# Two buffers for the staged rows of routed tiles, requested one tile sooner, with loops unrolled by two, and three small changes

## What was changed

- The staged rows of a tile go to one of two buffers by the parity of the tile, each with its own semaphore; the rows of t + 3, not t + 2, are requested in the turn of t. SyncE requests the first three. The table has one more tile at its end.
- The routed loops of TensorE and ScalarE are unrolled by two, so that the parity is known when the program is built; odd tiles at either end are written out.
- VectorE takes the output of the routed tile t - 1 after the low part of the hidden values of t (before: ahead of it), and normalises t - 2 where the take was (before: t - 1 at the end).
- SyncE requests the shift rows of head 0 ahead of the v stack and of the stores of block 6.
- GpSimd splits the shared weights in pieces of 512 columns (before: 2048).
- The router computes the counts of loads for both buffers with a few more small operations.

```diff
--- before.py
+++ after.py
@@ -169,7 +169,7 @@
     GW = LINE + BAND
     COPIES = 32
     bias_d = scratch("bias_d", (HEADS, COPIES, GW), FP32)
-    sorted_x_d = scratch("sorted_x_d", ((ROUTED_TILES + 2) * P, XR), FP32)
+    sorted_x_d = scratch("sorted_x_d", ((ROUTED_TILES + 3) * P, XR), FP32)
     context_d = scratch("context_d", (BATCH, SEQ, EMBD), FP32)
 
     parts_d = scratch("parts_d", (EXPERTS, P, 2, 3 * WCOLS), FP32)
@@ -305,7 +305,7 @@
         tile_slot = sb("tile_slot", [P, ROUTED_TILES], INT32)
 
 
-        expert_end = sb("expert_end", [P, EXPERTS + 3], INT32)
+        expert_end = sb("expert_end", [P, EXPERTS + 6], INT32)
         recip = sb("recip", [P, KC])
         stats = sb("stats", [P, JB, 6])
         mean_var = [sb(f"mean_var{i}", [P, JB, 2]) for i in range(2)]
@@ -318,10 +318,12 @@
         c_rows, s_rows, o_rows = (pool_of(s_pre)(n, [P, EMBD]) for n in ("c_rows", "s_rows", "o_rows"))
         id_pair = pool_of(s_pre)("id_pair", [P, 2], INT32)
         ids = pool_of(s_pre)("ids", [P, 1 + ROUTED_TILES], INT32)
+        stage_late = pool_of(s_pre)("stage_late", [P, EMBD])
         s_pre.close()
         x1_t = [sa(f"x1_t{i}", [P, CB, BLK]) for i in range(2)]
         x_stage = sa("x_stage", [P, EMBD])
         xt_hi, xt_lo = (sa(n, [P, CB, P], FP32R) for n in ("xt_hi", "xt_lo"))
+        stages = (x_stage, stage_late)
         s_early = ExitStack()
         early = pool_of(s_early)
         x_res_early = early("x_res_early", [P, JB, EMBD])
@@ -387,7 +389,7 @@
         scattered = sem("scattered")
         w_loaded = [sem(f"w_loaded{m}") for m in range(3)]
         w_split = sem("w_split")
-        stage_loaded = sem("stage_loaded")
+        stage_loaded = [sem(f"stage_loaded{i}") for i in range(2)]
         f_xt_psum, f_xt_hi, f_xt_lo = sem("f_xt_psum"), sem("f_xt_hi"), sem("f_xt_lo")
         f1_done, gelu_done, hidden_done = sem("f1_done"), sem("gelu_done"), sem("hidden_done")
         ht_psum, ht_hi_done, ht_lo_done = sem("ht_psum"), sem("ht_hi_done"), sem("ht_lo_done")
@@ -560,10 +562,10 @@
             sp.wait_ge(far_stored, 4 * 16)
             sp.wait_ge(stacks_cleared, 2 * GROUPS * BATCH)
             load_qk(sp, 0, 0, stack_loaded[0])
+            sp.wait_ge(shift_stored, SHIFT_STORES // 2 * 16)
+            load_shift(0, 0)
             load_v(sp, 0, 0)
             store_qkv(NBLK - 2, 0)
-            sp.wait_ge(shift_stored, SHIFT_STORES // 2 * 16)
-            load_shift(0, 0)
             store_qkv(NBLK - 1, 1)
             store_bound(1)
             for stored in qk_stored:
@@ -645,15 +647,17 @@
                     sp.dma_start(by_group(context_d, a, g), context[g * VCOLS:(g + 1) * VCOLS, a * JB:(a + 1) * JB, :]).then_inc(context_stored, 16)
 
             def load_stage(t):
-                sp.wait_ge(f_xt_psum, t + 1)
-                sp.dma_start(x_stage[:, :], sorted_x_d[t * P:(t + 1) * P, 0:EMBD]).then_inc(stage_loaded, 16)
+                sp.dma_start(stages[t % 2][:, :], sorted_x_d[t * P:(t + 1) * P, 0:EMBD]).then_inc(stage_loaded[t % 2], 16)
 
             for a in range(NBLK - 1):
                 store_context(a)
             sp.wait_ge(zero_filled, 16)
             sp.wait_ge(scattered, TILES * 16)
             load_stage(0)
+            sp.wait_ge(f_xt_lo, TILES + 1)
             load_stage(1)
+            sp.wait_ge(f_xt_psum, 2)
+            load_stage(2)
             store_context(NBLK - 1)
             sp.dma_start(ids[:, 1:1 + ROUTED_TILES].bitcast(FP32), sorted_x_d[0:ROUTED_TILES * P, EMBD:EMBD + 1].rearrange("(t p) c -> p (t c)", p=P),
                          allow_slow_non_contiguous=True).then_inc(ids_loaded, 16)
@@ -735,8 +739,15 @@
             def split(index, slot, m):
                 raw, high = w_raw[slot][:, m, :], w_parts[:, slot, 0, m, :]
                 pool.wait_ge(w_loaded[m], 16 * (index + 1))
-                step(nc.gpsimd.tensor_tensor(high, raw, one_col[:, :].to_broadcast([P, WCOLS]), ALU.mult))
-                done = nc.gpsimd.tensor_tensor(w_parts[:, slot, 1, m, :], raw, high, ALU.subtract)
+                low = w_parts[:, slot, 1, m, :]
+                for at in range(0, WCOLS, BLK):
+                    cols = slice(at, at + BLK)
+                    step(nc.gpsimd.tensor_tensor(high[:, cols], raw[:, cols], one_col[:, :].to_broadcast([P, BLK]), ALU.mult))
+                for at in range(0, WCOLS, BLK):
+                    cols = slice(at, at + BLK)
+                    done = nc.gpsimd.tensor_tensor(low[:, cols], raw[:, cols], high[:, cols], ALU.subtract)
+                    if at + BLK < WCOLS:
+                        step(done)
                 if m < 2:
                     step(done)
                 else:
@@ -954,9 +965,9 @@
                 act.wait_ge(f_xt_psum, t + 2)
                 nc.scalar.activation(xt_hi[:, :, :].rearrange("p c k -> p (c k)"), f_xt, ACT.Copy).then_inc(f_xt_hi, 1)
 
-            def next_stage(t):
+            def next_stage(t, par):
                 high_x(t + 1)
-                act.dma_start(x_stage[:, :], sorted_x_d[bass.ds(t * P + 2 * P, P), 0:EMBD]).then_inc(stage_loaded, 16)
+                act.dma_start(stages[1 - par][:, :], sorted_x_d[bass.ds(t * P + 3 * P, P), 0:EMBD]).then_inc(stage_loaded[1 - par], 16)
 
             def tile(n, middle, end):
                 for half in range(2):
@@ -987,11 +998,15 @@
                 tile(n, middle, lambda: beside(2))
             act.wait_ge(route_ready, 1)
             last = last_tile(act)
-            with act.Fori(0, SURE_TILES) as t:
-                tile(t + TILES, lambda: next_stage(t), lambda: None)
-            with act.Fori(SURE_TILES, ROUTED_TILES) as t:
-                with act.If(last + 1 > t):
-                    tile(t + TILES, lambda: next_stage(t), lambda: None)
+            with act.Fori(0, SURE_TILES // 2) as i:
+                for par in range(2):
+                    tile(2 * i + (par + TILES), lambda: next_stage(2 * i + par, par), lambda: None)
+            with act.Fori(SURE_TILES // 2, ROUTED_TILES // 2) as i:
+                for par in range(2):
+                    with act.If(last + 1 > 2 * i + par):
+                        tile(2 * i + (par + TILES), lambda: next_stage(2 * i + par, par), lambda: None)
+            with act.If(last + 1 > ROUTED_TILES - 1):
+                tile(ROUTED_TILES - 1 + TILES, lambda: next_stage(ROUTED_TILES - 1, 0), lambda: None)
 
 
         @block.vector
@@ -1318,7 +1333,13 @@
                 yield
                 step(ts(expert_end[:, 0:EXPERTS], end[:, :], float(TILES), None, ALU.add))
                 step(ts(expert_end[:, EXPERTS + 1:EXPERTS + 2], end[:, EXPERTS - 1:], -1.0, None, ALU.add))
-                step(ts(expert_end[:, EXPERTS + 2:EXPERTS + 3], end[:, EXPERTS - 1:], 2.0, 16.0, ALU.add, ALU.mult))
+                step(ts(expert_end[:, EXPERTS + 3:EXPERTS + 4], end[:, EXPERTS - 1:], -2.0, None, ALU.add))
+                for par in range(2):
+                    loads = starts[:, par:par + 1]
+                    step(ts(loads, end[:, EXPERTS - 1:], float(3 - par), None, ALU.add))
+                    step(ts(fslot[:, :], ramp_routed[:, :], 2.0, loads, ALU.mult, ALU.is_lt))
+                    step(nc.vector.tensor_reduce(loads, fslot[:, :], AX.X, ALU.add))
+                    step(ts(expert_end[:, EXPERTS + 4 + par:EXPERTS + 5 + par], loads, 16.0, None, ALU.mult))
                 step(ts(expert_end[:, EXPERTS:EXPERTS + 1], end[:, EXPERTS - 1:], 16.0, None, ALU.mult))
                 yield
 
@@ -1365,18 +1386,20 @@
                 low_x(TILES + t + 1)
                 if first:
                     take_shared(TILES - 1)
-                else:
-                    take_routed(t - 1)
+                elif not isinstance(t, int) or t > 1:
+                    normalise_routed(t - 2)
 
             dve.wait_ge(route_ready, 1)
             last = last_tile(dve)
             tile(TILES, lambda: middle(0, True), lambda: None)
-            tile(TILES + 1, lambda: middle(1, False), lambda: normalise_routed(0))
-            with dve.Fori(2, SURE_TILES) as t:
-                tile(t + TILES, lambda: middle(t, False), lambda: normalise_routed(t - 1))
+            tile(TILES + 1, lambda: middle(1, False), lambda: take_routed(0))
+            tile(TILES + 2, lambda: middle(2, False), lambda: take_routed(1))
+            with dve.Fori(3, SURE_TILES) as t:
+                tile(t + TILES, lambda: middle(t, False), lambda: take_routed(t - 1))
             with dve.Fori(SURE_TILES, ROUTED_TILES) as t:
                 with dve.If(last + 1 > t):
-                    tile(t + TILES, lambda: middle(t, False), lambda: normalise_routed(t - 1))
+                    tile(t + TILES, lambda: middle(t, False), lambda: take_routed(t - 1))
+            normalise_routed(dve.value_load(expert_end[0:1, EXPERTS + 3:EXPERTS + 4], min_val=SURE_TILES - 2, max_val=ROUTED_TILES - 2))
             take_routed(last)
             normalise_routed(last)
 
@@ -1558,10 +1581,10 @@
```

(41 more changed lines are left out.)

## What the kernel has to compute

```python
def geglu(x, w1, w2, w3):
    return gelu(x @ w1) * (x @ w2) @ w3

x = layernorm(x + attention(x))         # 16 heads, bias[bucket(k - q)] * 8
logits = x @ Wg
idx = argmax(logits, axis=-1)
shared = geglu(x, w1s, w2s, w3s)
final = sum over e of where(idx == e, geglu(x, W1[e], W2[e], W3[e]), 0)
x = layernorm(x + shared + final)
```

## The kernel as it stood

| | |
|---|---|
| time before, median of 3 runs | 1820.97 us (1820.66 to 1822.24) |
| the profiled execution: its own time | 1824.14 us |
| its span | 1822.3 us |
| mean granted clock of TensorE | 0.984 |
| TensorE busy (PE) | 1735.5 us, 95% |
| ScalarE busy (ACT) | 1162.8 us, 64% |
| VectorE busy (DVE) | 658.0 us, 36% |
| GpSimd busy (POOL) | 523.1 us, 29% |
| chain that ended last: PE | 87% |
| chain that ended last: DMA `x_stage<-sorted_x_d` | 4% |

### One profiled run, no edit

One profiled execution on the slowest core, in us unless ns is written; L12 is line 12 of the kernel. 1 busy time (PEld: TensorE's weight loads), 2 busy tenths in 40 slices (PEclk: granted clock), 3 DMA queues, 4 the chain that ended last, 5 costly groups with the idle time before them and its releaser, 6 DMA issues.

```text
span 1822.3 us, 33865 instructions
## 1 busy us (share of the span) xinstructions
PE 1735.5 (95%) x10895; PEld 967.9 (53%) x10896; DVE 658.0 (36%) x1507; ACT 1162.8 (64%) x1436; POOL 523.1 (29%) x579
## 2 busy tenths in 40 slices
PE   7969999999999999999999989999999999999995
PEld 6822222222222222222222358888888778888885
DVE  6833222222222222222222343444454333343342
ACT  3359999999999999999999942222222222222221
POOL 5335453343424243433000010000006132232232
PEclk9989999999999999999999999999999999999998
DMA  7998886657475756566242240000203664424210
GB/s 188 335 205 166 249 204 174 181 129 198 116 198 138 176 146 164 168 142 180 37 68 41 40 162 12 12 12 13 70 13 108 221 261 175 168 78 191 112 36 27
DMA packets 148101, 242.19 MB, mean 133 GB/s; under 512 B 84141, under 2 KB 113327, under 8 KB 135857
## 3 DMA queue, kind: packets, MB, share of 16 engines
q1 hardware_dynamic: 120464, 142.48, 29.5%
q0 software_dynamic: 20080, 93.72, 17.2%
q10 hardware_dynamic: 7504, 5.29, 1.1%
HBM read 150.50 MB, written 91.98 MB: 133 GB/s over the span
## 4 chain that ended last, share of the span: by engine, by line
PE 87%; DMA 4%; ACT 2%; DVE 2%; issue 2%; SPq 1%; ACTq 0%; POOL 0%; POOLq 0%; DVEq 0%
PE psum L1501 27%; PE psum L1485 22%; PE psum L1576 19%; PE psum L1587 10%; DMA x_stage<-sorted_x_d 4%; PE psum L1596 3%; ACT probs L934 2%; PE psum L1535 2%; PE psum L1410 2%; PE psum L1530 1%; PE psum L1540 1%; PE psum L1423 1%; PE psum L1564 0%; SPq L520 0%; DMA k_d<-k_lo 0%
## 5 line engine op out<-in xcount | busy, mean ns | idle before, releaser
L934 ACT ACTIVATE probs<-psum 128x1024 f32<-128x1024 f32 x1024 | 942.0, 1130 | 32.1 <-DVE psum L1156 29.3
L1501 PE MATMUL psum<-probs,v_stack 128*32 128x512 f32 x4096 | 546.6, 606 | 0.0
L1485 PEld LDWEIGHTS psum<-q_stack,k_stack 64*128 64x128 f32 x2048 | 188.6, 184 | 553.3 <-ACT probs L934 542.0
L1485 PE MATMUL psum<-q_stack,k_stack 64*128 64x512 f32 x2048 | 457.7, 493 | 20.1 <-ACT probs L934 14.5
L1156 DVE TENSOR_TENSOR psum<-psum,band 128x256 f32<-128x256 f32 (+3 forms) x608 | 217.3, 359 | 682.3 <-PE psum L1485 676.4
L1576 PE MATMUL psum<-w_parts,xt_hi 128*128 (+1 forms) x1088 | 346.3, 400 | 8.2 <-issue 3.4
L964 ACT ACTIVATE hidden<-psum 128x512 f32<-128x512 f32 x136 | 81.4, 599 | 324.7 <-PE psum L1576 324.7
L1576 PEld LDWEIGHTS psum<-w_parts,xt_hi 128*128 128x128 f32 x1088 | 200.6, 188 | 57.1 <-issue 16.0
L1576 PE MATMUL psum<-w_parts,xt_lo 128*128 (+1 forms) x544 | 214.2, 394 | 0.0
L1587 PE MATMUL psum<-w_parts,ht_hi 128*128 (+1 forms) x1088 | 207.6, 291 | 6.7 <-issue 4.7
L781 POOL TENSOR_TENSOR pre_hi<-pre_raw,one_col 128x512 fp32r<-128x512 f32 x96 | 99.9, 1040 | 388.1 <-DMA pre_raw<-in_L_ffn_W 382.4
(11 more groups left out here) (192 smaller groups left out, 1104.4 us busy)
## 6 DMA issues: line engine op xcount, KB each, us to landing
w_parts<-parts_d SPq DMA_DIRECT2D x16, 3072.0 KB, 14.9
pre_raw<-in_L_ffn_W POOLq DMA_DIRECT2D x24, 1024.0 KB, 17.7
parts_d<-pre_hi POOLq DMA_DIRECT2D x24, 1024.0 KB, 5.9
parts_d<-pre_lo POOLq DMA_DIRECT2D x24, 1024.0 KB, 9.5
k_stack<-k_d SPq DMA_DIRECT2D x64, 256.0 KB
q_stack<-q_d SPq DMA_DIRECT2D x64, 128.0 KB
k_stack<-k_d SPq DMA_DIRECT2D x64, 128.0 KB
k_stack<-far_d SPq DMA_DIRECT2D x64, 112.0 KB
```

Of the source, the lines that this page charges most:

```text
L934: nc.scalar.activation(probs[:, at:at + 2, :], score_buf[BUF[n]], ACT.Exp).then_inc(exp_done, 1)
L1485: last = mm(buf[:, slot, :], k_stack[par][group, kc * P:(kc + 1) * P], q_stack[par][group, at:at + BLK], start=True, stop=True)
L1501: last = mm(p_acc[b][VCOLS * qb:VCOLS * (qb + 1), :], v_stack[b][:, kc, :], probs[:, c % RING * QB + 2 * half + slot, :], start=kc == 0, s ...
```

## On the chip

The kernel now needs 1.1% less time.

| | before | after |
|---|---|---|
| time, median of 3 | 1820.97 us | 1802.09 us (1798.43 to 1802.64) |
| ratio, 95% interval | | 0.9889 (0.9866 to 0.9911) |
| span of the profiled execution | 1822.3 us | 1796.7 us |
| TensorE busy | 1735.5 us | 1722.2 us |
| mean granted clock of TensorE | 0.984 | 0.989 |

The kernel is 18.9 us faster; 29 us were forecast. Lines of the kernel after: L1599 is the up projection (before L1576), L1610 the down projection (L1587), L1254 VectorE's take (L1239), L1269 its normalisation, L842 the scatter, L830 the copy of the index pair, L835 the gather, L1508 the scores, L1171 the addition of the bias table.

The account below looks back on a forecast made before the run. TensorE was taken to set the pace in the routed part, waiting six times for staged tiles. The terms -25 - 3 - 3 - 2 + 4 = -29 us gave 1792 us, range 1783 to 1803.

Parts of the forecast that it names:

- the main term: Routed part: a second buffer and earlier request remove TensorE's six waits for staged tiles, -25 us.
- the loop's term: Routed tiles: a loop's turn may cost about 0.3 us a tile; halving the turns gives perhaps -3 us, least certain.
- The step on the six waits: Routed part: each wait for a staged tile costs 4.2 us over two ordinary tiles; all six gone, 25 us.
- the price of the new order on VectorE: Routed part: the take behind the low part makes the gather's request later and shrinks its slack, +4 us.
- The front's two terms: Ahead of the experts: earlier shift rows return about 3 us at the first scores, shorter split pieces 2 us.
- The split's term: GpSimd's split of the shared weights: shorter pieces let VectorE in between and return 2 us of TensorE's idle time.
- The strongest rival: VectorE's new order delays 35 routed tiles by 0.8 us, +28 us; three waits stay; 1832 us; slower by over 0.2%: 0.03.

## Looking back

### Why the prediction had the direction and missed a third of the gain

The forecast was 29 us of gain, 1792 us, in a range of 1783 to 1803; the kernel gained 18.9 us and took 1802.09 us, 0.9 us inside the range. The direction and the main term were reasoned rightly. That the time stayed inside the range was partly luck: the loop's term came out 3.7 us larger than it was priced and covered part of what the other terms missed.

**The main cause.** The gain comes from requesting the staged rows one tile sooner. Beside an expert's 3 MB of weights a request of staged rows lands 10.4 to 12.4 us after its issue, where one alone takes about 2.1 us, and with one buffer TensorE waited for it six times. With two buffers and the early request these waits are all gone; with the request alone moved back by a tile they returned (14.5 us in seven) and the kernel took 1821.85 us, ratio 1.0005 to before. The Trainium skill, "DMA: Bandwidth & Descriptors", section "Issuing engines are not separate DMA queues", states that transfers from all issuing engines run on the same 16 DMA engines and interleave; the traces agree: rows requested by ScalarE slow down while SyncE's weights move.

**The step on the six waits held.** The prediction took all six waits for staged rows as gone and priced each at 4.2 us, 25 us in all. Measured from tile to tile in the first trace of before they cost 6.5, 2.8, 4.3, 4.1, 4.2 and 4.3 us, 26.2 us. The wait itself is less than half of that (10.5 us in six). A second gap behind the transpositions adds 0.4 to 0.9 us each time, 4.1 us in all; the transpositions are 1.6 us slower; and the six down projections behind the waits took 26.8 us, 9.8 us more than six ordinary ones of 2.83 us. About 8 us of that are TensorE's clock, an estimate (26.8 - 6 x 3.1), since behind the second wait, at a granted clock of 1.00, the down projection took 3.11 us, and behind the first and the fifth the clock was at the lower level, 1.2 GHz (kernel before; stretch, its length, TensorE busy, granted clock, the rest DMA):

```profile
1449.50:1452.30 2.80, 2.74 (x13) 0.50 0.76 263
...
1494.60:1497.60 3.00, 3.00 (x25) 1.00 0.14 44
...
1653.50:1655.70 2.20, 2.20 (x10) 0.50 0.21 60
```

Over whole stretches around such waits the granted clock was 0.87 (1429 to 1455 us) and 0.92 (1575 to 1596 us), and 1.00 in 1600 to 1625 us, where no wait stood. The Trainium skill, "TensorE: Matmul & The Clock Gate", section "HAM oscillation — how this bites in real kernels", tells of waits for DMA behind which matmuls restart at the lower clock; these rows agree. In the kernel after, the five waits for the take in the loop, 0.9 to 1.6 us each, left the granted clock at 1.00 and the down projection at 3.10 us.

**The step that failed is the price of the new order on VectorE.** The prediction put 4 us against the change, because the gather would be requested a little later. The new order moves two things: the take goes behind the low part, and the normalisation of t - 2 goes to the middle of the next tile. The second was not followed through. The scatter of finished rows waits for the normalisation; the scatter holds the pair of index columns, so the next gather cannot even be set up until it has landed. Beside a weight load the trace shows the scatter issued at 1513.29, landed 8.24 us later, the gather issued at 1522.73, landed 7.74 us later, the take at 1530.49 and the down projection at 1531.17 us. Two slow transfers in series replace one, and TensorE waits. Four such waits in the loop cost 2.0, 2.0, 2.4 and 1.9 us from tile to tile, 8.3 us together. In the last tile the late take makes the gather late, and the gather has nothing to hide behind: from its up projection to the take that tile takes 17.0 us and took 15.2 us, 1.8 us more. That is 10.1 us where 4 us stood. Two runs show that this is the cause. With VectorE's order alone put back the kernel took 1794.06 us, 8.8 us less than the change beside it (1802.84 us), and its routed part was 6.8 us shorter. With the new order kept and an index column of the gather's own it took 1794.28 us, 8.6 us less, and its routed part was 8.2 us shorter, as much as the four waits had cost. Either way those four gathers leave in time, though beside a weight load one still takes about 8 us to land.

**One cost stood in no term.** The very first gather waits for the table of indices, lands 8.2 us after its issue beside a weight load, and TensorE waits 0.93 us for the take; with about 0.5 us of slower work behind it that is about 1.5 us, an estimate. The new order is not its cause: with the old order put back the wait at this place was 2.82 us, and with the index column of its own 0.8 us. In the kernel before it was hidden behind a wait for staged rows.

**The loop's term was right in kind and too small.** 3 us were given for half as many turns. An ordinary tile went from 9.82 to 9.63 us, which over 35 tiles is 6.7 us: up projections behind a turn take 5.77 us, the others 5.51 us. No run undid the unrolling alone; this rests on the rows of the two traces, and that VectorE's new order has no part in it on one more: with that order put back two ordinary tiles still took 19.2 us.

**The front's two terms, 5 us, were not there.** The prediction gave 3 us to the earlier request of the shift rows and 2 us to the split in pieces. The kernel before with the front's two changes alone took 1821.35 us against 1822.08 us, ratio 0.9998 (0.9986 to 1.0010). The earlier shift rows did let the scores start 4.3 us sooner, at 104.7 for 109.0 us. But ScalarE needs scores to which VectorE has added the bias table, and VectorE began that at 109.50 us, when the program lets it pass its wait for the table's twelve loads, the last of them issued at 96.8 us. The first exponential moved from 110.66 to 110.13 us. In all six traces with the earlier shift rows the scores began sooner, at 104.4 to 107.0 us, but the first exponential fell at 109.4, 110.1, 110.1, 112.4, 112.6 and 113.0 us, for 110.7 and 110.9 us in the two traces of the kernel before: on average no sooner. The row names no releaser for VectorE, so that the table's loads are the limit is argued from the program and not shown; that the first exponential is not bound by the shift rows is shown. The split's term was read from one meeting of two instructions: VectorE's product of 4.37 us beside GpSimd's subtraction of 4.55 us. A second trace of the same kernel had 1.11 us for it, and TensorE lost nothing there (busy 14.71 of 15 us, for 11.77 in the first trace). The Trainium skill, "SBUF — State Buffer", section "Who interferes with whom", states that a VectorE instruction with two SBUF inputs contends with a GpSimd instruction that reads SBUF, and that the one that issues second blocks. Both traces agree: each product, begun second, ended 0.3 us behind GpSimd's instruction. In pieces of 512 columns the product took 1.23 us in the first trace after. What the pieces are worth depends on which instructions happen to meet.

**The sum.** For the routed part, by the first pair of traces: -26.2 (waits for staged rows) - 6.7 (turns) + 8.3 (waits behind scatter and gather) + 1.5 (first gather) + 1.8 (last tile) = -21.3 us. That pair itself differs by 22.4 us; one tile of 11.06 us in the kernel before, with no wait for staged rows in it, is most of what is left. Measured from the first staged transposition to the end: 406.5, 403.5 and 405.3 us in three traces with the old routed part, 405.1 us on average, and 384.1 us twice with the new one, -21.0 us. The medians differ by 18.9 us. The remaining 2 us lie ahead of the routed part, where the first staged transposition fell anywhere from 1412.6 to 1419.0 us in traces with the new front and at 1412.9 and 1415.8 us in two with the old one; that spread was not traced to a cause. Between the two traces of the changed kernel 2.9 us of the 6.4 us are there at the first exponential (110.13 and 112.98 us) and 5.0 us at the first up projection (1071.1 and 1076.1 us). The front's changes alone showed no such cost in the median.

**The strongest rival** had VectorE's new order delay every routed tile by 0.8 us. It did not: two ordinary tiles take 19.26 us with the new order and 19.2 us with the old one put back. The order cost only where a weight load made the scatter and the gather slow, and in the last tile. In the loop it was the late normalisation that cost, and in the last tile the late take.

### What to carry to other kernels

When a step is moved later on an engine that is not the bottleneck, follow everything that waits for it through the buffers it holds: here a normalisation that nobody on TensorE needs held a scatter, the scatter an index column, and the column the next gather. When one wait is taken away, look at what ended beneath it: the first gather's lateness was there before and showed only then. Transfers that are short when alone have to be sized by their time beside the big loads (8 us for 2.5 to 2.9 us here), and two of them in series do not fit where one does. A loss seen once in one trace, where two engines happen to meet, is worth a second trace before it is counted as a gain.

### What was not expected of the hardware

- A short wait can cost as much behind it as in it: waits for staged rows of 1.1 to 3.1 us, each with a second gap of 0.4 to 0.9 us behind the transpositions, were often followed by down projections of 4.4 to 5.5 us in place of 2.83 us, while behind single waits of 0.9 to 1.6 us for the take they took 3.10 us. Which of the waits is followed by the slow product changes between executions of one kernel (five of 4.4 us or more in one trace of the kernel before, three in the other). The six products together took 26.8 us in one trace and 23.9 us in the other, and that is nearly all of the 3 us by which the routed parts of these two traces differ.
- In ordinary tiles the turn of a loop costs TensorE about 0.3 us: 5.77 us for the up projection behind it, 5.51 us for the one in the middle of the body. It does not always show: in the kernel before, where every up projection of a routed tile stands behind a turn, three of the five that followed a slow down projection (4.4 to 5.5 us) took 5.50 to 5.51 us.
